# Neighbour lists for four row tiles at a time, in a program written out, with rows p*32+t in partition p

### Which function is being tuned?

```python
h = relu(layernorm(x))
x = x + max over j with adj[i, j] != 0 of h[j]
h = relu(layernorm(x))
e_new = h @ W.T
e = leaky_relu(e_new @ a[:128] + (e_new @ a[128:]).T, 0.01)
e = where(adj > 0, e, -9e16)
x = x + relu(softmax(e, axis=-1) @ e_new)
```

### What was edited?

List building goes over groups of pairs, 1, 1, 2, 2, 2, 2, 2, 2, 1 and 1 of them: the keys are read pair by pair, but taking them apart, the places of the edges and the lists are done once per group, when its last pair's keys are read. A group of n tiles has 4n+1 gather blocks, and the buffers of gathered rows and cuts are for two groups of four tiles. Pairs 2 to 15 are scanned three steps after their keys instead of two; the indices of every group are kept for the second half. The adjacency of pair s+1 instead of s+2 is squared in step s. Row p*32+t of x, h, the adjacency, the embedded rows and the output lies in partition p of tile t, before it was row t*128+p; the matmul that takes the diagonal out of the keys has other operands for it. All steps of both halves are written out, without loops. Cut to its core:

```diff
+MOST = 4
+GBLOCKS = SHARE * MOST + 1
...
-LEAD = 6
+GROUPED = (1, 1, 2, 2, 2, 2, 2, 2, 1, 1)
+BACK = {2: [0], 3: [1], 15: [12], 16: [13], 17: [14], 18: [15], **{p + 3: [p] for p in range(2, 12)}}
 EARLY = 2
+SQ = 1
+LAST = 22
...
-        x_v = x.rearrange("(t p) d -> p t d", p=P)
-        adj_v = adj.rearrange("(t p) n -> p t n", p=P)
+        x_v = x.rearrange("(p t) d -> p t d", t=T)
+        adj_v = adj.rearrange("(p t) n -> p t n", t=T)
...
+        def closes(s):
+            return next((g for g, pairs in enumerate(GROUP_PAIRS) if pairs[-1] == s), None)
+        def back(s):
+            return BACK.get(s, [])
...
+        def span(g):
+            return GROUP_PAIRS[g][0] * 2, len(GROUP_PAIRS[g]) * 2
...
-                if within(i, -5):
+                for e in back(s - 3):
+                    sp.wait_ge(emb_saved, e + 1)
+                    sp.dma_start(pair(e_v, e), pair(EN, e)).then_inc(emb_stored[e % 2], 16)
...
+            def gather(table, width, half, g, blocks):
+                    k = (b // SHARE) * BLOCKS + b % SHARE if b < SHARE * span(g)[1] else span(g)[1] * BLOCKS - 1
+                    pool.indirect_dma_start(out=rows(g, half)[:, b, 0:width], out_offset=None, in_=table,
+                                            in_offset=bass.IndirectOffsetOnAxis(ap=idx[:, g, k:k + 1], axis=0)).then_inc(gathered[g % 2][b], 16)
+            def fetch(table, width, half, g, freed):
+                t0, n = span(g)
+                for u in range(n):
+                    if g >= 2:
+                        old, m = span(g - 2)
+                        pool.wait_ge(freed, old + min(u + (u == n - 1), m - 1) + 1)
                     settled(pool, "pool")
+                    gather(table, width, half, g, range(SHARE * u, SHARE * (u + 1) + (u == n - 1)))
...
+            for g in range(len(GROUPED)):
+                pool.wait_ge(idx_ready, g + 1)
+                if g == len(GROUPED) - 1:
+                    pool.wait_ge(signed, 2 * T)
+                fetch(h_rows, D, 0, g, gt_made)
...
+            for g in range(len(GROUPED)):
+                fetch(e_rows, EW, 1, g, num_made)
...
+            def save_cut(t):
+                act.wait_ge(cut_made, t + 1)
+                wait(act, scanned, t - 2 * MOST + 1)
+                act.activation(cut[:, t % (2 * MOST), :], back_ps[:, 0:EDGES], ACT.Copy).then_inc(cut_saved, 1)
...
+            def step(s):
+                    if when and 2 <= s + SQ < PAIRS:
                         for u, h in halves:
+                            square(s + SQ, u, h)
...
+                ps, rs, es = back(s), back(s - 1), back(s - 2)
+                cuts = range(*(lambda t0, n: (t0, t0 + n))(*span(closes(s)))) if closes(s) is not None else ()
                 squares(((0, 0), (0, 1)), not late)
...
+                if ps:
+                    save_scan(ps[0], 0)
+                if es:
+                    save_turned(es[0])
+                squares(((1, 0), (1, 1)), not late)
+                if ps:
+                    save_scan(ps[0], 1)
...
+                if rs:
+                    normalise(rs[0])
+                squares(((0, 0), (0, 1), (1, 0), (1, 1)), late)
+                for t in cuts[:1]:
+                    save_cut(t)
+                if es:
+                    save_emb(es[0])
+                for t in cuts[1:]:
+                    save_cut(t)
...
+                if ps:
+                    scan_max(ps[0], 0)
+                if g is not None:
+                    t0, n = span(g)
+                    w = n * SLOTS
+                    left = top[:, 0:n, :].rearrange("p u s -> p (u s)")
...
+                a = link.did(dve.tensor_tensor_scan(begin[:, 1:n], list_ps[:, 4:4 + n - 1], base[:, 1:n], 0.0, ALU.add, ALU.max))
+                link.did(dve.tensor_copy(NV[:, 0:n, 0:19], above_ps[:, 0:n, 0:19]))
...
+                a = link.did(dve.tensor_tensor(carry[:, 0:n], begin[:, 0:n], base[:, 0:n], ALU.subtract))
...
+                b = link.did(dve.tensor_tensor(start[:, take], list_ps[:, 0:n], carry[:, 0:n], ALU.add))
...
+                ends = iter([(p, u, part) for p in back(s + 1)[:1] for u in range(2) for part in range(2)])
+                def fill():
+                    for p, u, part in itertools.islice(ends, 1):
+                        row_ends(p, u, part)
+                fill()
+                if g is not None:
+                    dve.wait_ge(lists_made, g + 1)
...
+                for p, u, part in ends:
+                    row_ends(p, u, part)
...
+            def step(s):
+                for p in back(s)[1:]:
+                    for u in range(2):
+                        for part in range(2):
+                            row_ends(p, u, part)
+                read_keys(s)
+                if closes(s) is not None:
+                    spans(closes(s))
+                lists(s)
+            for s in range(LAST):
+                step(s)
...
+            def cuts(g):
+                t0, n = span(g)
+                for u in range(n):
+                    wait(pe, cut_saved, t0 + u)
+                    if u == 0:
+                        wait(pe, back_saved, 2 * sum(len(back(s)) for s in range(GROUP_PAIRS[g][-1] + 1)))
...
+            def step(s):
+                ps, es, g = back(s), back(s - 2), closes(s)
+                more = s + 1 < PAIRS
+                if ps:
+                    turn_gathered(ps[0], 0)
+                if more and s >= EARLY:
+                    codes(s + 1, 0)
+                if ps:
+                    pe.wait_ge(cut_saved, min(T, sum(span(f)[1] for f in range(len(GROUPED)) if GROUP_PAIRS[f][-1] < s)))
+                    turn_back(ps[0], 0)
+                if es:
+                    turn_h1(es[0])
+                if ps:
+                    turn_gathered(ps[0], 1)
+                if more and s >= EARLY:
+                    codes(s + 1, 1)
+                if es:
+                    embed(es[0])
+                if g is not None:
+                    starts(g)
+                if ps:
+                    pick_ends(ps[0], 0)
+                    turn_back(ps[0], 1)
+                if g is not None:
+                    fill_lists(g)
+                if ps:
+                    pick_ends(ps[0], 1)
+                for p in ps[1:]:
...
+                if more and s < EARLY:
+                    codes(s + 1, 0)
+                    codes(s + 1, 1)
+                if g is not None:
+                    cuts(g)
+                for e in es[1:]:
+                    turn_h1(e)
+                    embed(e)
+            for s in range(LAST):
+                step(s)
...
```

More of the change, by code:

```diff
@@ L34 @@
 BASE = OFF * OFF
-LEAD = 6
+GROUPED = (1, 1, 2, 2, 2, 2, 2, 2, 1, 1)
+GROUP_PAIRS = [list(range(sum(GROUPED[:g]), sum(GROUPED[:g + 1]))) for g in range(len(GROUPED))]
+GROUP_OF = [g for g, n in enumerate(GROUPED) for _ in range(n)]
+BACK = {2: [0], 3: [1], 15: [12], 16: [13], 17: [14], 18: [15], **{p + 3: [p] for p in range(2, 12)}}
 EARLY = 2
+SQ = 1
+LAST = 22
 C_ID, C_TRI, C_ROW1, C_IOTA, C_G = 0, P, 2 * P, 3 * P, 3 * P + EDGES
 C_PB = C_G + GROUPS
-C_S = C_PB + BLOCKS
+C_S = C_PB + BLOCKS * MOST
 C_P1 = C_S + SLOTS
@@ L46 @@
 C_E0 = C_TRI2 + P
-CONSTS = C_E0 + 1
+C_DW = C_E0 + 1
+C_DC = C_DW + P
+DIAGW = GROUPS + T - 1
+C_BASE = C_DC + DIAGW
+CONSTS = C_BASE + MOST
 def constants():
@@ L158, in build @@
         end = sb("end", [P, T])
[L159 removed]
+        begin = sb("begin", [P, MOST])
+        carry = sb("carry", [P, MOST])
         diag = sb("diag", [P, T], I32)
@@ L252, in build @@
         cut_made, cut_saved = sem("cut_made"), sem("cut_saved")
-        gathered = [[sem(f"gathered{q}_{b}") for b in range(PBLOCKS)] for q in range(2)]
+        gathered = [[sem(f"gathered{q}_{b}") for b in range(GBLOCKS)] for q in range(2)]
         gt_made, scanned = sem("gt_made"), sem("scanned")
@@ L303, in wait, with place, rows, landed @@
             eng.wait_ge(s, value)
[L305 to L325, removed]
+        def span(g):
[4 more added lines that the diff above has]
+            return BACK.get(s, [])
+        def place(t):
+            g = GROUP_OF[t // 2]
+            return g, t - span(g)[0]
+        def rows(g, half):
+            return G_last if half == 0 and g == len(GROUPED) - 1 else G[:, g % 2, :, :]
+        def landed(g, b, half):
+            use = lambda k, n: sum(1 for f in range(k) if f % 2 == g % 2 and b <= SHARE * span(f)[1])
+            return 16 * (use(g + 1, 0) + (use(len(GROUPED), 0) if half else 0))
         def pair(buf, i, cols=slice(None)):
@@ L373, in _ @@
                 load_half(1, c // 2, c % 2)
[L375 to L378, removed]
+            def step(s):
+                if s + 2 < PAIRS:
+                    load(s + 2)
+                if s == PAIRS - 2:
                     with nc.allow_non_contiguous_dma(reason="diagonal"):
                         sp.dma_start(diag[:, :], diag_v).then_inc(diag_in, 16)
-                if within(i, -5):
[L383 to L390, removed]
```

(177 more changed lines are left out.)

411 lines of the change are left out of this document (148 added, 263 removed).

### Where does the old version spend its time?

The page is one execution under the profiler, slowest core; times in us unless marked ns, Lnnn a source line. Parts: engine busy times, 40 slices in busy tenths (PEclk is TensorE's granted clock), DMA queues, the critical chain, the costliest instruction groups (busy, mean ns, idle before and its releaser), DMA issues.

```text
span 497.3 us, 9796 instructions
## 1 busy us (share of the span) xinstructions
PE 327.6 (66%) x2631; PEld 274.6 (55%) x2631; DVE 341.9 (69%) x1550; ACT 329.8 (66%) x503; POOL 279.1 (56%) x292
## 2 busy tenths in 40 slices
PE   0235658888788877788867736655658566666763
PEld 0124457767676666677656623654547555555652
DVE  5894668999889989899998441555655555555554
ACT  2957788888887987878333343666765766676662
POOL 0005434666566555566566317777776777777750
PEclk9988798999999999999979865799995998998898
DMA  9999999999999999997222112222222222233220
GB/s 275 404 393 408 376 360 398 350 340 378 352 347 328 312 330 350 340 329 161 47 55 53 38 37 54 55 64 59 65 64 58 67 63 62 64 62 67 62 53 18
DMA packets 40429, 95.72 MB, mean 192 GB/s; under 512 B 10960, under 2 KB 27472, under 8 KB 32208
## 3 DMA queue, kind: packets, MB, share of 16 engines
q1 hardware_dynamic: 31184, 76.42, 42.5%
q0 software_dynamic: 9216, 18.97, 16.7%
HBM read 89.04 MB, written 6.32 MB: 192 GB/s over the span
## 4 chain that ended last, share of the span: by engine, by line
DVE 28%; issue 21%; DMA 18%; POOL 15%; PE 9%; ACT 5%; DVEq 2%; POOLq 1%; SPq 0%
POOL G L417 15%; DMA G<-e_rows,idx 8%; DMA adj_in<-in_adj_dram 8%; ACT mask L447 3%; DVE S L636 2%; DVE keys L680 2%; DVE top L677 2%; DVE scan L629 2%; PE seg_ps L1149 1%; PE seg_ps L1050 1%; PE front_ps L1133 1%; DMA X<-in_x_dram 1%; ACT H L459 1%; DVE ge_s L761 1%; DVE X L652 1%
## 5 line engine op out<-in xcount | busy, mean ns | idle before, releaser
L417 POOL DMA_INDIRECT G<-h_rows,idx x144 | 139.0, 965 | 139.5 <-DVE idx L807 96.6
L417 POOL DMA_INDIRECT G<-e_rows,idx x144 | 140.0, 972 | 62.7 <-issue 41.4
L447 ACT ACTIVATE mask<-adj_in,minus_off 128x2048 bf16<-128x2048 int32 x64 | 127.6, 1995 | 12.6 <-DMA adj_in<-in_adj_dram 12.6
L1024 PE MATMUL front_ps<-mask,code_w 128*128 128x256 bf16 x512 | 65.7, 285 | 0.0
L543 ACT ACTIVATE adj_in<-gt_ps 128x640 f32<-128x640 f32 x32 | 22.5, 705 | 59.6 <-PE gt_ps L1141 59.6
L1024 PEld LDWEIGHTS front_ps<-mask,code_w 128*128 128x128 bf16 x512 | 52.4, 102 | 7.8
L476 ACT ACTIVATE scanT<-back_ps 128x640 f32<-128x640 f32 x32 | 22.3, 698 | 50.8 <-PE back_ps L1040 50.7
L629 DVE TENSOR_TENSOR_SCAN scan<-cut,gt_ps 128x640 f32<-128x640 bf16 x32 | 47.3, 1480 | 10.4 <-PE gt_ps L1034 6.2
L1133 PE MATMUL back_ps<-cst,G 128*128 128x128 f32 x160 | 33.0, 330 | 26.0 <-DMA G<-e_rows,idx 25.9
L1050 PE MATMUL seg_ps<-scanT,S 128*128 128x128 f32 x320 | 45.3, 291 | 6.2 <-ACT scanT L476 5.8
L1149 PE MATMUL seg_ps<-G,adj_in 128*128 128x128 f32 x320 | 44.4, 289 | 1.6 <-ACT adj_in L543 1.6
(11 more groups left out here) (152 smaller groups left out, 741.4 us busy)
## 6 DMA issues: line engine op xcount, KB each, us to landing
adj_in<-in_adj_dram SPq DMA_DIRECT2D x64, 1024.0 KB, 8.4
G<-h_rows,idx POOLq DMA_INDIRECT x144, 6.0
G<-e_rows,idx POOLq DMA_INDIRECT x144, 2.6
e_rows<-EN SPq DMA_DIRECT2D x16, 130.0 KB
X<-in_x_dram SPq DMA_DIRECT2D x4, 512.0 KB, 7.1
h_rows<-H SPq DMA_DIRECT2D x4, 512.0 KB, 9.0
out_dram<-O SPq DMA_DIRECT2D x32, 64.0 KB
cst<-in_constants_dram SPq DMA_DIRECT2D x1, 779.5 KB, 5.2
```

The source lines that it names most:

```text
L417: pool.indirect_dma_start(out=G[:, q, b, 0:width], out_offset=None, in_=table, in_offset=bass.IndirectOffsetOnAxis(ap=idx[q][:, k:k + 1], ...
L447: act.activation(mask[:, q, u, h * HALF:(h + 1) * HALF], adj_in[:, u, h * HALF:(h + 1) * HALF], ACT.Square, bias=minus_off[:, :], accum_ou ...
L1024: pe.matmul(keys, code_w[:, k, :], mask[:, q, u, k * GROUPS:(k + 1) * GROUPS], start=False, stop=False)
```

### How fast was the old version?

| | |
|---|---|
| time of the kernel, median of 3 | 500.46 us |
| the profiled execution's own time | 499.12 us |
| its span in the profile | 497.3 us, 9796 instructions |
| PE, PEld busy | 327.6 us (66%), 274.6 us (55%) |
| DVE, ACT busy | 341.9 us (69%), 329.8 us (66%) |
| POOL busy | 279.1 us (56%), 292 instructions |
| mean granted TensorE clock | 0.922 |
| moved over the span | 95.72 MB in 40429 packets |

### What happened to the run time?

Run time went up by 25.7%.

The changed kernel takes 628.8 us (median of 4 runs, 628.56 to 631.91) against 500.39 us before (median of four runs; the 500.46 us above is that of three): a ratio of 1.2569, with a 95% interval of 1.2507 to 1.2631. It is slower by 128 us. The profiled execution spans 627.1 us and has 8471 instructions; the mean granted TensorE clock is 0.833, before it was 0.922.

The account below looks back on a forecast made before the run. VectorE was taken to bound the steps up to 265 us, GpSimd's gathers the stretch from 297 to 484 us. 500.5 - 16 (steps) - 4 (tail) - 8 (gathers) = 472 us, range 457 to 492.

Parts of the forecast that it names:

- near 13.2 us: First half, up to 265 us: steps of 14.5 us expected to fall to near 13.2 us, ScalarE being busy 12.0 us.
- end nearer to the last keys: Tail from last keys to second stretch: loads end nearer to the last keys, given 4 us of gain.
- The prediction's own way to a slower kernel: First half: bursts of 17 gathers hold six large groups 4 us longer each, costing 24 us, time 516 us; slower 0.11.
- 16 us in the steps: First half: twelve steps, shortened to near 13.2 us each by half as many list passes, give 16 us.
- 4 us in the tail: From the last keys to the second stretch: 4 us of gain, with gathers and barrier kept.
- 147 ns forecast: VectorE list passes: about 147 ns of each short instruction are fixed, whatever its column count.
- 24 x 147 ns: VectorE list pass: some 24 short instructions' fixed parts, 3.5 us, saved per two steps.
- 1.8 us: VectorE in the first half: saving per step from halving the list passes of pairs 2 to 13.
- half of which was to go: VectorE in the first half: half of the 1.35 us idle per step goes, making 2.4 us saved.
- 138 instead of 144 gathers: Second half, 297 to 484 us: GpSimd issues 6 fewer gathers at 1.30 us each, saving 8 us.
- The row order: Whole kernel: the new row order is off the path, with no time given to it.

### Why was the prediction wrong?

The forecast was 472 us, and the time is 628.8 us.

**The main cause: squaring one step ahead of the keys instead of two costs 120 us.** With the squares put back to two steps ahead, and nothing else, the changed kernel took 508.3 us, 120.5 us less; with the squares moved to one step ahead in the changed kernel's order, and nothing else of the change, the kernel before took 635.0 us (one run), 134 us more. The adjacency of pair s+1 is then squared in the very step in which TensorE multiplies it into keys. ScalarE's program has two squares, a copy of TensorE's turned scan, two squares; TensorE's has the keys of one tile, then the turned scan. So TensorE waits 4 us for the squares, ScalarE waits for TensorE's matmuls behind them, and this happens twice a step: a step of 14.5 us became one of 25.6 us in the turn measured. Between 102 and 360 us TensorE waits 79.4 us for squares, and ScalarE 102.0 us for the turned scan. The Trainium skill, "Trainium Architecture — The Big Picture", section "Inside one NeuronCore", says that every engine has its own instruction stream and that they meet only through semaphores; the trace agrees, with those two waits.

**The step that failed** is the one that put steps "near 13.2 us": it took each engine's busy time per step as the floor (12.0 us on ScalarE, the transfers busy 0.96 of the time) and read the shorter distance only as loads that "end nearer to the last keys". The busy times of ScalarE and VectorE were read rightly and hardly changed (331.9 and 326.6 us over the whole span, 329.8 and 341.9 us before). What decided was the order in which two in-order programs name each other's results, and a step took 25.6 us. The diff showed it: the squares of s+1 and the key matmuls of s+1 both in step s, with the copy of the turned scan between them. The prediction's own way to a slower kernel, bursts of 17 gathers that hold each of six large groups 4 us in program order, named program order but priced it at 24 us; it should have been worked out as a chain.

**Two parts of the 120 us.** With all four half tiles squared ahead of the first copy, still one step ahead, the time was 538.1 us (one run): 90.7 us of the cost is the order within the step. And TensorE, idle for some 4 us ahead of each burst of key matmuls, works the burst for the most part at the lower of its clock's two levels: 2.9 to 3.4 us for 16 key matmuls on the chain against 1.75 us before, with a mean granted clock of 0.79 from 102 to 308 us where the kernel before had 1.00 from 95 to 226 us. With 32 extra matmuls filling each wait the clock was 0.99 and the time 576.5 us (one run), 52.3 us less. The two overlap, since the better order also takes a wait away, and do not add up. The Trainium skill, "TensorE: Matmul & The Clock Gate", Part 1, gives two states of the clock, 1.2 GHz by default and 2.4 GHz after sustained work; the trace agrees, with bursts that differ by 3.41/1.75 = 1.95.

**Lists for four tiles: expected to save 16 us in the steps and 4 us in the tail, measured a loss.** With the squares two steps ahead, lists for four tiles took 508.3 us, and lists per pair, with the scan two steps after the keys as before, 496.05 us. Between the two, the first half loses 14.1 us until the last keys are read and the tail behind them 5.9 us. The fixed part of one short VectorE instruction was read rightly (147 ns forecast, 146 and 149 ns measured), and some 24 of them fall away per two pairs (from 59.0 to 47.2 instructions a pair). But 24 x 147 ns did not come: VectorE's busy time fell by only 13.2 - 12.2 = 1.0 us a pair, not 1.8 us, since neighbouring short instructions overlap, as these two of the kernel before show, 0.18 and 0.17 us long and 0.10 us apart:

```profile
184.14 0.18 DVE L697 TENSOR_TENSOR rem<-top,powr 128x32 f32<-128x32 f32 x1
184.24 0.17 DVE L700 CAST topi<-top 128x32 int32<-128x32 f32 x1
```

And VectorE's idle time, half of which was to go, rose from 1.35 to 3.3 us, so a pair took 15.5 instead of 14.5 us. On the chain of such a turn the list pass, four cuts between TensorE and ScalarE, the squares and the next scan follow one another. Which of these links costs the time was not settled: moving squares ahead of the cuts, so that ScalarE would not stand idle during the long list pass, changed nothing for the better (513.5 us).

**The second half was right.** 138 instead of 144 gathers were to give 8 us; from the first gather of that half to the end it is 193.2 us instead of 201.1 us, and with the squares two steps ahead 192.0 us with the groups against 199.8 us with lists per pair.

**The row order and the written-out program** were given nothing. With both, lists per pair and two steps ahead, the kernel takes 0.9918 (0.9886 to 0.995) of the time before, a gain of 4.7 us; which of the two brings it is not shown. In sum, taken back one after the other: +120.5 us for the squares, +12.3 us for the groups and their later scans, -4.7 us for the rest.

### What carries over to other kernels?

Where two engines work in program order, count how many hand-overs lie in one step before adding up busy times: if an engine's work for the next step stands between the other's producer and consumer of this step, they take turns, however idle both look. Here one step of distance between squares and keys was worth 120 us, and with that distance gone, all squares ahead of the first copy that waits for TensorE gave 90.7 us back. And a fused pass that makes fewer instructions shortens busy time by less than the sum of their durations; here the longer pass also came with more waiting, for a reason that stays open.

### What did the runs show of the hardware?

Filling TensorE's waits with useless matmuls made the kernel 52 us faster in one run: 832 more matmuls, and a granted clock of 0.99 instead of 0.78 from 102 to 300 us. Some 24 short VectorE instructions fewer in two pairs took away only 2.1 us of busy time, about 90 ns each, though one alone shows 147 ns fixed: their spans overlap, with starts 0.10 us apart at 0.17 us each. And reading the adjacency with 512 KB from partition to partition moved no less than with 16 KB: with lists per pair and two steps ahead, 348 GB/s from 95 to 226 us with the transfers at 0.97, against 339 GB/s at 0.96 in the kernel before.
